# A fused perceiver block: weight steps respread over VectorE, value halves placed later, and the second batch's rows kept in their PSUM bank

**Trace summary.** One profiled execution on the slowest core, in us unless ns is written; L12 is line 12 of the kernel. 1 busy time (PEld: TensorE's weight loads), 2 busy tenths in 40 slices (PEclk: granted clock), 3 DMA queues, 4 the chain that ended last, 5 costly groups with the idle time before them and its releaser, 6 DMA issues.

```text
span 345.0 us, 7433 instructions
## 1 busy us (share of the span) xinstructions
PE 333.9 (97%) x2580; PEld 266.2 (77%) x2580; DVE 256.7 (74%) x452; ACT 250.6 (73%) x1164; POOL 50.9 (15%) x61
## 2 busy tenths in 40 slices
PE   7989899999999999999999999999999999889996
PEld 7878678888888888888887788688788888636555
DVE  2898879985998699869876784478655755647993
ACT  3456299887889688879887598687899898935300
POOL 8003011111111111111111021111111111202000
DMA  7998931396439644993496549473634344840001
GB/s 255 293 273 207 206 79 38 96 202 147 101 88 201 150 98 104 196 269 93 105 202 205 162 128 219 101 275 78 210 96 101 91 102 112 251 175 1 2 0 61
DMA packets 43287, 49.78 MB, mean 144 GB/s; under 512 B 5097, under 2 KB 24817, under 8 KB 43121
## 3 DMA queue, kind: packets, MB, share of 16 engines
q1 hardware_dynamic: 43232, 49.30, 56.3%
q10 hardware_dynamic: 16, 0.00, 0.0%
HBM read 23.60 MB, written 0.52 MB: 70 GB/s over the span
## 4 chain that ended last, share of the span: by engine, by line
PE 89%; DVE 5%; ACT 4%; issue 1%; POOL 0%; POOLq 0%
PE score L829 14%; PE att L836 9%; PE proj L758 8%; PE proj L760 8%; PE proj L759 8%; PE proj L768 8%; PE proj L770 8%; PE proj L769 8%; ACT ex L689 2%; PE score L803 2%; PE score L776 2%; PE att L776 1%; DVE q0S L1224 1%; PE proj L993 1%; PE score L1011 1%
## 5 line engine op out<-in xcount | busy, mean ns | idle before, releaser
L689 ACT ACTIVATE ex<-score,negmax 128x128 f32<-128x128 f32 x512 | 181.4, 392 | 42.6 <-DVE negmax L1384 42.0
L689 ACT ACTIVATION_READ_ACCUMULATOR ex<-score,negmax 128x1 f32 x512 | 117.8, 230 | 0.0
L1384 DVE TENSOR_REDUCE negmax<-score 128x4 f32<-128x512 f32 x128 | 86.1, 680 | 30.1 <-PE score L829 30.1
L491 POOL TENSOR_TENSOR vn<-v,rsums 128x512 f32<-128x512 f32 x31 | 33.9, 1094 | 221.6 <-DVE rsums L1392 221.6
L768 PE MATMUL proj<-wkv_hi,ctxT_hi 128*128 128x512 f32 (+1 forms) x144 | 53.5, 371 | 1.5 <-DVE v L1192 1.5
L770 PE MATMUL proj<-wkv_hi,ctxT_lo 128*128 128x512 f32 (+1 forms) x144 | 53.2, 369 | 0.0
L769 PE MATMUL proj<-wkv_lo,ctxT_hi 128*128 128x512 f32 (+1 forms) x144 | 53.1, 369 | 0.0
L760 PE MATMUL proj<-ctxT_hi,wkv_lo 128*128 128x512 f32 x120 | 47.5, 396 | 0.0
L758 PE MATMUL proj<-ctxT_hi,wkv_hi 128*128 128x512 f32 x120 | 47.5, 396 | 0.0
L759 PE MATMUL proj<-ctxT_lo,wkv_hi 128*128 128x512 f32 x120 | 47.5, 396 | 0.0
L829 PE MATMUL score<-q1S,kS 128*128 128x256 f32 x192 | 35.3, 303 | 0.0
(11 more groups left out here) (255 smaller groups left out, 423.4 us busy)
## 6 DMA issues: line engine op xcount, KB each, us to landing
kS<-k_hi SPq DMA_DIRECT2D x120, 64.0 KB, 2.1
kS<-k_hi SPq DMA_DIRECT2D x60, 128.0 KB, 2.4
kS<-k_lo SPq DMA_DIRECT2D x58, 128.0 KB, 2.3
raw<-in_ctx SPq DMA_DIRECT2D x28, 256.0 KB, 5.0
raw<-in_ctx SPq DMA_DIRECT2D x1, 1024.0 KB, 5.0
ex<-in_L_xattn_Wkv SPq DMA_DIRECT2D x2, 512.0 KB, 7.2
v<-in_L_xattn_Wq SPq DMA_DIRECT2D x1, 1024.0 KB, 10.2
ex<-in_L_xattn_Wkv SPq DMA_DIRECT2D x1, 1024.0 KB, 11.9
```

The costliest lines, as they stand in the source:

```text
L491: nc.gpsimd.tensor_tensor(vn[:, q % 2].rearrange("p t (j d) -> p t j d", j=HG), v[:, u % 2, :, m * P:(m + 1) * P].rearrange("p t (j d) -> ...
L689: ins = nc.scalar.activation(ex[:, q % 2, t, j], score[t][:, j * TQ:(j + 1) * TQ], ACT.Exp, bias=negmax[:, t, j:j + 1], accum_out=sums[:, ...
L1384: nc.vector.tensor_reduce(negmax[:, t], score[t][:].rearrange("p (j q) -> p j q", j=HG), AX.X, ALU.max, negate=True).then_inc(maxed, 1)
```

**Old kernel.**

- median of three runs: 346.88 us (346.13 to 347.44)
- profiled execution, its own time: 346.69 us
- its span in the profile: 345.0 us
- TensorE matmul busy: 333.9 us (97%)
- VectorE busy: 256.7 us (74%)
- ScalarE busy: 250.6 us (73%)
- GpSimd busy: 50.9 us (15%)
- chain that ended last: PE 89%, DVE 5%, ACT 4%, issue 1%

**Task.**

```
x = x + xattn(layernorm(x), ctx, xWq, xbq, xWkv, xbkv, xWo, xbo)
    # scores = q k^T / sqrt(32); softmax over the QUERIES (axis 2); out = attn v; out @ Wo + bo
x = x + attn(layernorm(x), aWq, aWk, aWv, aWo, abo)
    # heads 0..3: causal softmax in a window of 128
    # heads 4..15: softmax(q) @ cumsum(k^T v) of the earlier blocks of 64, k = elu(k) + 1
x = x + ffn(layernorm(x), fW, fb)
    # q, s = nearest value of a 6-bit grid per block of 32, scale = max|.| / 7.5, rows and weight
    # out = (xq * xs) @ (wq * ws).T + fb
```

**Patch.** Four things. The Y pieces stand behind slots 118 to 121 instead of 114, 116, 118 and 120. The 44 quantisation steps of the weight leave out the slots in which the context is turned and reach to slot 73 instead of about 53, and the weight's four transposes stand at slots 78 to 83 instead of 62 to 67. The second batch's cross projection has its second group of heads behind the last slot instead of in slot 126, and its last group directly behind the last mix, ahead of the first batch's self projection of group 1. And the second batch's rows stay in their bank: VectorE adds the bias there, the self projection accumulates on them, and ScalarE's copy, GpSimd's addition and the identity matmul go; the global values of that batch use the other bank.

```diff
--- before.py
+++ after.py
@@ -65,7 +65,7 @@
             plan[slot_of(u, 3, 0)] = ("K", 1, u + 1)
             plan[slot_of(u, 3, 2)] = ("V", 3, u + 1)
 
-    for t, g in enumerate((114, 116, 118, 120)):
+    for t, g in enumerate((118, 119, 120, 121)):
         plan[g] = ("Y", t, UNITS - 1)
     return plan
 
@@ -86,9 +86,10 @@
 
 
 QUANT_STEPS = 11
-QUANT_SLOTS = [g for g in range(3, ALL_SLOTS) if g % 8 != 5][:QUANT_STEPS * C]
-
-WEIGHT_TURN = (62, 64, 65, 67)
+QUANT_IN = (0, 1, 2, 3, 4, 5, 7, 9, 15)
+QUANT_SLOTS = [g for g in range(3, 74) if g % SLOTS in QUANT_IN or g > 61][:QUANT_STEPS * C]
+
+WEIGHT_TURN = (78, 80, 82, 83)
 QUANT_AT = {g: divmod(n, QUANT_STEPS) for n, g in enumerate(QUANT_SLOTS)}
 
 FIRST_QUANT = 5
@@ -115,7 +116,7 @@
 FFN_FIRST = 9
 
 ROWS_1 = (120, 124)
-CROSS_1 = (122, 126)
+CROSS_1 = (122,)
 QUERIES_MOVE, OUT_WEIGHT_LOAD = range(9, 9 + 3 * Q_COPIES, 3), 50
 
 TAIL_SIGNALS = (
@@ -260,7 +261,7 @@
         lqk_bank = (att[0], score[0])
         gqk_bank = (att[0], score[3])
         lv_bank = (att[0], att[1])
-        gv_bank = (att[0], proj[0])
+        gv_bank = (att[0], att[0])
         dots_bank = (att[0], proj[1])
         gqT_bank = (att[0], score[0])
         dotsT_bank = (att[0], score[1])
@@ -539,8 +540,6 @@
             attn_ready(1)
             norm_power(1)
             ffn_power(0)
-            pool.wait_ge(done["rows_kept"], 1)
-            add_bias(1, 1)
             ffn_power(1)
 
         @block.scalar
@@ -724,8 +723,6 @@
             norm_T_out(1)
             act.wait_ge(done["norm_T_half"], 1)
             nc.scalar.activation(flat3(normT[:, 1, C // 2:]), late_bank[:, E // 2:], ACT.Copy).then_inc(done["norm_T_late"], 1)
-            act.wait_ge(done["norm_ready"], B)
-            nc.scalar.activation(xt[:, 1], cross_bank[1][:], ACT.Copy).then_inc(done["rows_kept"], 1)
             lqk_out(1)
             gk_exp(1)
             gq_exp(1)
@@ -840,6 +837,8 @@
 
             def mix(q):
                 pe.wait_ge(scaled, q + 1)
+                if q > QUARTERS - C:
+                    pe.wait_ge(done["rows_1"], q - (QUARTERS - C))
                 for t in range(UT):
                     ins = mix_tile(q, t)
                 ins.then_inc(mixed, 1)
@@ -909,7 +908,7 @@
 
                 pe.wait_ge(w_loaded["v", b], 16)
                 if b:
-                    pe.wait_ge(done["rows_kept"], 1)
+                    pe.wait_ge(rows_step[0], 1)
                 for c in range(C):
                     for half, rows in enumerate((slice(HALF, P), slice(0, HALF))):
                         cols = slice(P + half * GW // 2, P + (half + 1) * GW // 2)
@@ -977,26 +976,26 @@
                                            start=True, stop=True)
                 ins.then_inc(done["glob_done"], 1)
 
-            def self_rows():
-
-                pe.wait_ge(done["bias_added"], B + 2)
-                pe.wait_ge(done["gv_out"], B)
-                nc.tensor.matmul(self_bank[1][:], ident[:], xt[:, 1], start=True, stop=False)
-
             def self_proj(b, groups):
                 pe.wait_ge(awo_loaded, 16)
+
+                if b:
+                    pe.wait_ge(done["rows_kept"], 1)
                 for m in groups:
                     if m == 0:
                         pe.wait_ge(done["loc_out"], b + 1)
                     if m or b == 0:
                         pe.wait_ge(done["glob_out"], b + 1)
                     ins = nc.tensor.matmul(self_bank[b][:], attnT[b][:, m], aWo_sb[:, m],
-                                           start=m == 0 and b == 0, stop=m == (0 if b else C - 1))
+                                           start=m == 0 and b == 0, stop=m == (0 if b else C - 1),
+                                           skip_group_check=b == 1)
                 if m == (0 if b else C - 1):
                     ins.then_inc(done["self_proj"], 1)
 
             def quant_T(b):
                 pe.wait_ge(done["quantised"], b + 1)
+                if b == 0:
+                    pe.wait_ge(done["gv_out"], B)
                 transposed_rows(b, [rows_chunk[b][:, c] for c in range(C)],
                                 quantT_bank[b], done["quant_T"], done["quant_T_half"])
 
@@ -1062,16 +1061,16 @@
 
             last = QUARTERS - 1
             pe.wait_ge(done["w_turned"], C)
-            cross(1, range(C - 2, C - 1))
+            cross(1, range(1, 2))
+            cross(1, range(2, 3))
             for t in range(UT):
                 if t == UT - 1:
                     self_proj(0, range(0, 1))
                 pe.wait_ge(last_scaled, t + 1)
                 ins = mix_tile(last, t)
             ins.then_inc(mixed, 1)
-            self_proj(0, range(1, 2))
             cross(1, range(C - 1, C))
-            self_proj(0, range(C // 2, C))
+            self_proj(0, range(1, C))
 
             norm_T(1)
             keep_clock(1, proj[1], xt_filler)
@@ -1083,7 +1082,6 @@
             kv(1)
             local_v(1)
             gq_T(1)
-            self_rows()
             global_heads(1)
             dots_T(1)
             self_proj(1, range(1, 2))
@@ -1431,6 +1429,9 @@
             norm_rows(1)
             for n in range(FFN_FIRST):
                 ffn_step(0, n)
+            dve.wait_ge(abo_loaded, 16)
+            nc.vector.tensor_tensor(self_bank[1][:], cross_bank[1][:], bias_rows[:, 1], ALU.add
+                                    ).then_inc(done["rows_kept"], 1)
             shift_global(1)
             gk_ready(1)
             mask_dots(1)
```

**Effect.** Run time went up by 0.97%.

The kernel after takes 350.12 us (median of 4 runs, 348.17 to 353.34) against 346.79 us before (4 runs). The ratio is 1.0097, 95% interval 1.0062 to 1.0132: slower by about 1%. The prediction had 346.0 us, range 344.4 to 347.4.

The account below looks back on a forecast made before the run. The prediction took TensorE to bound the kernel almost everywhere between 60 and 294 us. Its terms, -0.3 - 0.1 - 0.15, rounded and with a little for hidden waits, became -0.9 us: 346.0 us, range 344.4 to 347.4.

Parts of the forecast that it names:

- the four half-width value pieces: Placed later, same TensorE work; ScalarE runs ahead and its unbroken run from 294.82 us effectively starts about 0.3 us earlier.
- Quantisation and turns spread: About eight VectorE steps, some 4 us, move to the stretch with 14.96 us, giving about 19; counted as nothing.
- The route to a slower kernel that the prediction named: At 180 to 200 us VectorE falls behind, TensorE waits about 2 us for score banks: 348.4 us; no separate chance.
- Behind the last mix: Self projection no longer precedes the last cross matmul; TensorE is ready for the transposes only about 0.1 us earlier.
- VectorE even: Second batch's tail: VectorE gains a 0.68 us addition, its scale step shrinks from 0.91 to 0.23 us.
- the 0.15 us: Second batch: 1.06 us identity matmul goes, global heads wait for the masked key-value product; about 0.15 us left.
- hidden waits: No place given: a little added when the named terms were rounded to -0.9 us; no separate size.

**Why the prediction was wrong.**

**The main cause: moving the last value pieces together made the second of them wait for a PSUM bank.** The prediction treated the four half-width value pieces (the projections of the second half of the value columns) as the same TensorE work wherever they stand, and counted 0.3 us gained. That step failed: it left out the rotation of the pieces over two PSUM banks. With the new slots the second value piece, behind slot 119, lands on the bank of the last key piece, whose drain by VectorE waits for a key copy to land, and TensorE stands 1.79 us. The copy lands 2.29 us behind its issue in the trace, VectorE then drains the bank in 0.76 us, and TensorE goes on. The Trainium skill, "DMA: Bandwidth & Descriptors", section "Anatomy of one DMA — SWDGE (gpsimd) path", gives a copy 2.0 us plus its bytes at 436 GB/s, an estimate of 2.3 us for these 128 KB; it states this for GpSimd's path, and the trace agrees with it for this copy, which SyncE issued. The size of the cause: moving the pieces alone, on the kernel before, took 349.41 us against 346.94 us, the whole change with only the pieces put back 346.52 us, and the whole change with only that piece in an idle bank 347.07 us, against 350.12 us. The pieces moved alone, with the second in an idle bank, took 346.59 us against 346.89 us beside them (ratio 0.9983 to 1.0007), so the 0.3 us that was counted as gained is not clear of the noise.

**What the prediction had no term for: the clock.** It took the removal of the second batch's identity matmul for a plain saving. TensorE now stands for 0.88 us in its place, and the mean granted clock fell below full speed (2.4 GHz) in three of four runs of the change, down to 0.985; the one run at 1.00 took 348.17 us, so about 2 us of the median of 350.12 us go with the clock. That something besides the bank wait and the moved pieces lowers it is shown on one chip: the change with the pieces put back, or with the second piece in the idle bank, was at 0.995 in 8 of 20 runs, the kernel before in none of 21. With the second piece in the idle bank the five runs at 0.995 have a median of 347.25 us and the five at 1.00 346.07 us. That it is the emptied place in the tail is likely, not shown: with 0.86 us of unused matmuls put there the clock was 1.00 in ten of ten runs and the median 346.31 us instead of 347.07 us, but those ten ran on another chip and in a later session than the kernel without them. The bank wait may lower the clock as well, since moving the pieces alone, with the identity matmul in place, had 0.995 in two of six runs and the same with the other bank in none of ten; six runs are few, and these too were on different chips. No profiled execution caught a fall while TensorE still had work, so in which stretch it lies is open.

**Quantisation and turns spread: counted as nothing, right within the noise.** VectorE has 17.84 us in 180 to 200 us, where about 19 was expected (five quantisation steps came there, not eight), and TensorE is busy for all 20.00 us. The route to a slower kernel that the prediction named, VectorE falling behind in that stretch, did not happen: the slower time came by another way. Whether the spread costs a little elsewhere is open: at about 268 us TensorE waits 0.5 us for VectorE's masked product of the first batch, 0.4 to 0.6 us in the traces of three other kernels with the spread and not in the one with the second piece in the idle bank; it waits 0.3 us there with the pieces alone moved and not in the kernel before.

**Behind the last mix: right in direction, too small.** From the end of the last mix to the norm's transposes it was 310.56 - 305.98 = 4.58 us and is 312.04 - 307.81 = 4.23 us; 0.35 us gained where 0.1 was counted.

**The second batch's rows: VectorE even, right; the 0.15 us, no.** The scale step took 0.23 us instead of 0.91 us once GpSimd's addition was gone, and the new addition took 0.69 us. The identity matmul's removal gave 0.02 us (1.29 to 1.27 us from the transposes to the global heads), since the masked key-value product ends last there. The prediction compared that product's end, 322.17 us, with 322.49 us, which is where the chain puts the global heads behind the identity matmul; TensorE's timeline has them start at 322.33 us already, 0.16 us behind the product, and they now start 0.14 us behind it (323.79 against 322.78 + 0.87 us).

**The total of the rest came out near, in part by luck.** Without the bank wait and at full clock the changed kernel has a median of 346.07 us in five runs, 0.9 us less than the 346.94 us of the kernel before beside it, and 0.9 us was forecast. But the terms that the prediction names add up to 0.55 us; the other 0.35 us, "hidden waits", came from no row, and of the named terms one was too small, one was 0.02 us and one is not clear of the noise. (The 348.4 us of its other way out does not quite add up either: 2 us on its 346.0 us are 348.0 us.) The median of all ten runs, 347.07 us, shows no gain: the runs with a lower clock give it back. With the filler in the tail the gain is 0.6 us, and the ratio's interval, 0.998 to 1.0002, still holds 1.

**What to carry to other kernels.**

When a piece of work moves in a plan with rotating banks or buffers, write down the new order and ask of each piece which one it now stands behind in its bank, and what the drain of that one waits for; an engine that is busy for 100% before says nothing about this. A matmul that runs while TensorE would wait anyway costs next to no time (0.02 us here), and taking it out may cost some, through the clock: look at the granted clock of every run, not of the profiled one alone, and run the kernels that are to be compared on the same chip. A median of few runs of a kernel whose clock falls in some of them mixes two times.

**What the runs showed of the hardware.**

A kernel with an idle place of 0.88 us in its tail had a granted clock of 0.995 in 5 of 10 runs, and the same with 0.86 us of unused matmuls there in 0 of 10, on another chip. A mean of 0.999 need not cost anything: in the profiled execution of the pieces moved alone with the second in the idle bank, which had that mean, the clock falls only behind the last matmul, which ends at 342.35 us. With the pieces put back, in a run of mean 1.00, it falls only behind the end of the span, 344.8 us. First the former, then the latter:

```profile
core 0: us, PE busy (x) PEld busy (x) DVE busy (x) ACT busy (x) POOL busy (x), PEclk, DMA share, GB/s
340.00:342.00 2.00, 2.00 (x11) 1.71 (x10) 0.48 (x2) 0.00 (x0) 0.00 (x0) 1.00 0.36 135
342.00:345.00 3.00, 0.35 (x2) 0.00 (x0) 0.42 (x1) 0.00 (x0) 0.00 (x0) 0.93 0.25 85
...
342.00:344.00 2.00, 0.16 (x1) 0.00 (x0) 0.42 (x1) 0.00 (x0) 0.00 (x0) 1.00 0.29 95
344.00:345.00 1.00, 0.00 (x0) 0.00 (x0) 0.00 (x0) 0.00 (x0) 0.00 (x0) 1.00 0.00 0
345.00:346.00 1.00, 0.00 (x0) 0.00 (x0) 0.00 (x0) 0.00 (x0) 0.00 (x0) 0.68 0.00 0
```

A VectorE step of 128x16 elements took 0.91 us, from 313.54 us, beside a GpSimd addition of 1.27 us (128x512) in the kernel before, and 0.23 us without it in the kernel after. GpSimd's row:

```profile
313.15 1.27 POOL L482 TENSOR_TENSOR xt<-xt,bias_rows 128x512 f32<-128x512 f32 x1
```
